# A seven-product split for the last pair of tiles too, an earlier third h sum, and weight sums behind tile 0

## What was changed

Four things differ. The last pair (`r` = 15) goes by seven products. The third h sum stands between the readings of P1 and P2 in VectorE's program, where it stood behind `red(a, 5)` and `variance`. The weight sums begin behind `quant_h` of tile 0: stages p = 0, 1, 2 now make 4, 6 and 6 of them, where they made 6, 6 and 4. GELU of the even quarters waits only for that quarter of the previous tile's `hbig` to be quantized, where GELU of sup 0 waited for all four. For the last pair the square of tile 29 also comes behind the four copies of tile 31, and `epi_b(30)` behind the reading of P4.

```diff
         def by_sevens(r):
-            return NPL <= r < NP - 1
+            return NPL <= r < NP
...
             def gelu(i, sup):
                 q.wait_ge(s_f, pf.index[i, sup] + 1)
-                if sup == 0 and i >= 1:
-                    q.wait_ge(s_hq, 4 * i)
+                if sup % 2 == 0 and i >= 1:
+                    q.wait_ge(s_hq, 4 * (i - 1) + sup // 2 + 1)
...
-                        if sup == 0 and i % 2 == 0 and p >= 2:
+                        if sup == (4 if i == NT else 0) and i % 2 == 0 and p >= 2:
                             square_second(2 * (p - 2) + 1)
...
-                if p < 3:
-                    weight_sum(6 * p)
+                if p in (1, 2):
+                    weight_sum(6 * p - 2)
...
-                if p < 3:
-                    weight_sum(6 * p + 1)
+                if p in (1, 2):
+                    weight_sum(6 * p - 1)
...
                 if win:
                     read_part(r, "P1")
+                    h_sum(r, 3)
                     read_part(r, "P2")
                 if early:
                     read_tile(2 * r, 0)
-                if plain:
-                    read_tile(2 * r, 0)
-                    read_tile(2 * r, 1)
-                    epi_a(2 * r, rd[2 * r, 1])
...
-                if win:
-                    h_sum(r, 3)
                 if a < NT:
                     red(a, 6)
-                if p < 3:
-                    weight_sum(6 * p + 2)
+                if p in (1, 2):
+                    weight_sum(6 * p)
...
                 if a < NT:
                     quant_h(a)
+                if p == 0:
+                    weight_sum(0)
...
                 if p < 3:
-                    weight_sum(6 * p + 3)
+                    weight_sum(6 * p + 1)
...
                 if p < 3:
-                    weight_sum(6 * p + 4)
+                    weight_sum(6 * p + 2)
...
                 if p < 3:
-                    weight_sum(6 * p + 5)
+                    weight_sum(6 * p + 3)
...
                 if win:
                     read_part(r, "P4")
                     epi_a(2 * r + 1, rd[r, "P4"])
-                if plain:
+                if r == NP - 1:
                     epi_b(2 * r)
-                    read_tile(2 * r + 1, 0)
-                    read_tile(2 * r + 1, 1)
-                    epi_a(2 * r + 1, rd[2 * r + 1, 1])
...
-            mm2(NT - 2, 0)
-            mm2(NT - 2, 1)
+            product(NP - 1, "P1")
+            product(NP - 1, "P2")
             for sup in range(8):
                 transp_behind(NT, sup)
-            mm2(NT - 1, 0)
-            mm2(NT - 1, 1)
+            for name in PNAMES[2:]:
+                product(NP - 1, name)
```

More of the change, by code:

```diff
@@ L1157, in vector_prog @@
                 early = 0 <= r < NPL
-                plain = r == NP - 1
                 if r >= 1:
@@ L1177, in vector_prog @@
                     h_sum(r, 2)
-                if p < 3:
-                    weight_sum(6 * p + 1)
+                if p in (1, 2):
+                    weight_sum(6 * p - 1)
                 if p >= 2:
                     final(2 * p - 4)
+                if p >= 2:
                     final(2 * p - 3)
```

## The program it belongs to

```python
# attention: b = 8, n = 4096, d = 1024
encR = einsum('bnd,de->bne', x, R)
scores = einsum('bnd,bmd->bnm', encR, x) + causal_mask
x = layernorm(x + softmax(scores, axis=2) @ x)
# bitlinear: ternary weights, 8-bit absmax activations per row
def bitlinear(x, W, b):
    w_scale = clip(mean(abs(W)), EPS); Wq = clip(round(W / w_scale), -1, 1) * w_scale
    x_scale = clip(max(abs(x), -1), EPS); xq = clip(round(x * 127 / x_scale), -128, 127) * x_scale / 127
    return einsum('bnd,hd->bnh', xq, Wq) + b
h = gelu(bitlinear(x, W1, b1))            # 1024 -> 4096
out = layernorm(x + bitlinear(h, W2, b2)) # 4096 -> 1024
```

## The kernel as it stood

| | before |
|---|---|
| median of 3 runs | 1645.87 us |
| profiled execution | 1645.11 us, span 1643.6 us on its slowest core (1638.7 to 1643.6) |
| PE busy | 1544.0 us (94%) |
| VectorE (DVE) busy | 966.3 us (59%) |
| ScalarE (ACT) busy | 669.7 us (41%) |
| granted TensorE clock, mean by core | 0.98 to 0.981 of full |
| chain that ended last | PE 73%, DVE 10%, issue 7%, DMA 6%, ACT 2% |

### One profiled run, no edit

How to read it: one execution, slowest core, us unless ns; L and a number is a source line. 1 busy time by engine, 2 the same in 40 slices (tenths; PEclk the granted TensorE clock), 3 DMA queues, 4 the chain that set the end, 5 groups by cost and what they waited for, 6 DMA issues and landing times.

```text
span 1643.6 us, 25834 instructions; the slowest of 8 cores (1638.7 to 1643.6 us)
## 1 busy us (share of the span) xinstructions
PE 1544.0 (94%) x8036; PEld 738.6 (45%) x8036; DVE 966.3 (59%) x2056; ACT 669.7 (41%) x1125; POOL 189.2 (12%) x301
## 2 busy tenths in 40 slices
PE   6878999999999999789999999999999999999995
PEld 3434454545445444334444444444444444444442
DVE  1323244453435544577776866877776787787752
ACT  1246554545424324334443344434444434444421
POOL 3111100010000001001111110111111111010101
PEclk9989999999999999999999999999999999999997
DMA  9946465766326559213222231331322223131101
GB/s 149 205 148 173 147 188 179 212 199 199 103 81 198 158 180 282 90 39 78 65 80 62 65 103 40 87 81 39 103 65 82 61 65 103 39 103 40 38 15 52
DMA packets 59462, 180.53 MB, mean 110 GB/s; under 512 B 6976, under 2 KB 15168, under 8 KB 59328
## 3 DMA queue, kind: packets, MB, share of 16 engines
q0 software_dynamic: 33552, 111.69, 26.3%
q1 hardware_dynamic: 21168, 50.41, 10.5%
q10 hardware_dynamic: 4608, 16.78, 2.5%
HBM read 147.39 MB, written 41.94 MB: 115 GB/s over the span
## 4 chain that ended last, share of the span: by engine, by line
PE 73%; DVE 10%; issue 7%; DMA 6%; ACT 2%; POOL 1%; DVEq 1%; ACTq 0%; POOLq 0%
PE bank L1421 19%; PE pav L1449 14%; PE pav L1360 13%; PE bank L1332 12%; PE pav L1461 5%; PE bank L1316 5%; DMA big<-enc 3%; DMA med<-w1t 3%; DVE stats L998 2%; PE bank L1390 2%; PE bank L1293 2%; DVE med L942 1%; PE bank L1413 1%; DVE stats L972 1%; DVE big L1120 1%
## 5 line engine op out<-in xcount | busy, mean ns | idle before, releaser
L1421 PE MATMUL bank<-big,med 128*128 128x512 fp8e4 x2048 | 476.8, 381 | 0.0
L807 ACT ACTIVATE big<-bank,stats 128x512 f32<-128x512 f32 x256 | 174.0, 691 | 365.1 <-PE bank L1421 350.1
L1421 PEld LDWEIGHTS bank<-big,med 128*128 128x128 bf16 x2048 | 194.6, 98 | 216.2 <-issue 18.9
L1332 PE MATMUL bank<-big,med 128*128 128x512 bf16 (+3 forms) x1152 | 251.5, 364 | 1.4 <-DVE med L880 1.4
L1360 PE MATMUL pav<-big,med 128*128 128x512 bf16 x1056 | 233.1, 379 | 0.8 <-ACT med L714 0.8
L998 DVE TENSOR_REDUCE stats<-big 128x1 f32<-128x512 f32 x256 | 170.1, 683 | 92.4 <-ACT big L807 75.4
L1449 PE MATMUL pav<-big 128*128 128x512 fp8e4 x832 | 189.0, 384 | 26.9 <-DVE big L1125 26.9
L727 ACT CAST med<-bank 128x1024 bf16<-128x1024 int8 x160 | 161.3, 1010 | 17.3 <-PE bank L1390 16.8
L1360 PEld LDWEIGHTS pav<-big,med 128*128 128x128 bf16 x1056 | 102.8, 98 | 121.3 <-issue 1.1
L1332 PEld LDWEIGHTS bank<-big,med 128*128 128x128 bf16 x1152 | 107.6, 98 | 104.1 <-issue 4.6
L900 DVE TENSOR_SCALAR_CACHE_REDUCE med<-bank 128x512 f32<-128x512 f32 x84 | 57.9, 691 | 154.2 <-PE bank L1332 149.6
(11 more groups left out here) (110 smaller groups left out, 1445.4 us busy)
## 6 DMA issues: line engine op xcount, KB each, us to landing
y1pre_h<-med ACTq DMA_DIRECT2D x32, 512.0 KB, 4.6
med<-w1t SPq DMA_DIRECT2D x32, 512.0 KB, 6.2
med<-w1t POOLq DMA_DIRECT2D x32, 512.0 KB, 4.7
med<-w2t POOLq DMA_DIRECT2D x32, 512.0 KB, 5.8
med<-w2t SPq DMA_DIRECT2D x32, 512.0 KB, 4.3
med<-y1pre_h POOLq DMA_DIRECT2D x32, 512.0 KB, 4.3
med<-enc POOLq DMA_DIRECT2D x32, 512.0 KB, 5.7
med<-b2b_i POOLq DMA_DIRECT2D x32, 512.0 KB, 7.4
```

Of the source, the lines that this page charges most:

```text
L807: q.activation(hbig(sup), bank[pf.slot[i, sup]][:, :], AF.Gelu, scale=s1c[:, i % 2:i % 2 + 1]).then_inc(s_g, 1)
L1332: mm = t.matmul(b[:, 0:w], encR(e)[:, 128 * (qi % 4):128 * (qi % 4 + 1)], efm(e, 512 * s, 512 * s + w), start=(e == 0), stop=(e == 7))
L1421: mm = t.matmul(bank[pf.slot[i, sup]][:, :], xf[:, 128 * d:128 * (d + 1)], w1tb(d)[:, 512 * sup:512 * (sup + 1)], start=False, stop=(d == 7))
```

## On the chip

The edit saved 1.6% of the run time.

The changed kernel takes 1619.66 us (median of 4 runs, 1619.14 to 1620.43), against 1645.91 us before in the same comparison: 26.25 us less, a ratio of 0.9841 with a 95% interval of 0.9824 to 0.9858.

What follows compares the result with a forecast made beforehand. The prediction took TensorE as busy nearly throughout the feed-forward part, stopping at one place of each pair. 1645.9 - 20.8 (pairs) - 4.5 (start) + 3.8 (end) = 1624.4 us; it predicted 1624.5 us, range 1618 to 1632.

Steps and rivals of the forecast that it cites:

- the step on which the prediction rested: Feed-forward pairs: P7 waits for the third h sum, 26.9 us in 12 waits; moving the sum up removes this wait.
- 13 pairs at 1.6 us: Feed-forward pairs: the net gain from the earlier third h sum, 13 x 1.6 = 20.8 us.
- 0.6 that come back: Each feed-forward pair: 0.6 us charged against the gain, when a transpose waits for a free bank.
- The mechanism named for this: Steady pairs: quantization, the fourth h sum and the copies behind it end up to a microsecond later; a transpose waits.
- 4.5 us for three weight sums: Start: three weight sums leave tile 0's chain, GELU waits for one quarter alone, and TensorE's stalls shrink by 4.5 us.
- the end (from the last half of `mm1` on) grows by 3.8 us: Last pair: a longer end, charged at 3.8 us; the pair saves 16 matmuls and gains nothing by it.
- The reason given: End: 64 matmuls (13.98 us) covered tile 31's quantization before; now 32 end near 1599 and P6 waits until about 1612.
- about 1612: End: the time in us until which P6 waits for copies, the square, h sums, final scalings and the reading of P1.
- the prediction had 3.5: End: 80 matmuls follow P6's wait, 3.5 us more than 64.
- 1 for `epi_b(30)`: End: `epi_b(30)` stands ahead of the last square, about 1 us.
- half of it cold: End before the change: the last 64 matmuls begin at 1612.67 and take 16.33 us, half of that cold.
- The largest term: Feed-forward pairs: the gain of 20.8 us over 13 pairs from the earlier third h sum.

## Afterwards

### Why the prediction was right, and where its sizes were off

**The main cause.** The kernel is 26.25 us faster because the third h sum no longer stands behind a GELU's maximum in VectorE's program. That maximum waits for ScalarE, while the sum's own inputs have long been there. Before, TensorE stood idle in front of the product that uses the sum for 2.2 to 2.5 us in each of 12 pairs, 26.9 us. With this sum alone moved, the kernel before ran at 0.9832 of its time; with this sum alone put back, the changed kernel took 1645.33 us, 0.9995 of before. This is the step on which the prediction rested, and it holds in both directions.

**Sums per pair.** The prediction took 13 pairs at 1.6 us (2.2 of the wait less 0.6 that come back), 20.8 us. The pairs by sevens gave 23.8 us, and 25.4 us with the sum alone moved. Three sizes were off. The count was wrong: 12 of the 13 pairs had the wait, since in the last one no further tile is prepared, fewer operations stand ahead of the sum, and it was early already; the waits were 26.9 us and not 28.6.

The term that was missing is the clock. On each of the 8 cores of the kernel before, two of the 12 products behind the wait (three on cores 2, 5 and 6) took 5.1 to 5.3 us where the others took 3.6, at a granted clock of 0.67 in the one shown below. That is some 1.6 us each, 3.2 us for two, on top of the 26.9 us. The changed kernel has no such product in this stage on any core. So 30.1 us went on a core with two, and 30.1 - 25.4 = 4.7 us came back, 0.4 us for each of 12 pairs; the prediction charged 0.6 for each of 13, 7.8 us. Against 20.8 us that is 1.7 us too much for the count, and 3.2 us too little for the clock and 3.1 us too little for what comes back: 25.4 us. The steady pair agrees: 58.18 us before and 56.28 with the sum alone moved, 1.9 us less against a wait of 2.2, so 0.3 us came back; some other pairs give back up to 0.4 us more. The mechanism named for this is in the trace, for 2.7 of the 4.7 us: the later quantization and fourth h sum hold back the first copy of the transposed tile, and a transpose then waits for its bank, 0.21 us in the pair shown. The other 2 us do not show as waits of that kind, and no run names their cause.

**The start.** The prediction took 4.5 us for three weight sums that leave tile 0's chain; tiles 0 and 1 take 5.0 us less (58.6 us, 63.5 before; on single cores 57.4 to 60.8). Three other runs with the same start took 58.6 to 59.3 us, so the gain is 4 to 5 us. With the sums alone put back they take 63.0 us, so these sums are the cause. The prediction called a wait of 4.42 us the largest there; the largest was one of 4.9 us for a GELU, and it fell to 0.9. It did not see that the moved sums cost 1.6 us later: with more of them in stage p = 2, VectorE is late in the first pair by sevens, and a product waits 0.61 us for it.

**The end.** The prediction said that the last pair gains nothing by the 16 matmuls it saves and that the end (from the last half of `mm1` on) grows by 3.8 us. It grew by 3.4 us against before, and with the last pair alone put back to four halves the end is 3.9 us shorter than with seven products. The reason given holds too. With four halves, 64 matmuls (14 us) run while the last tile is quantized; with seven products only 32 can, since the other five need data of the last tile. P6 started at 1581.90 on the slowest core, 9.1 us after the last transposes, behind a chain of copies, square, sums, scalings and a reading. With the two scalings (0.81 us each, with their small companions 2.2 us) put behind that reading, P6's wait fell from 9.1 to 6.9 us and the end by 2.5 us. Term by term, in medians of 8 cores: P6 began 1.6 us earlier than the last 64 matmuls did before (the prediction's "about 1612" makes it some 0.7), from there to the last matmul it took 3.7 us more (20.0 us, 16.3 before; the prediction had 3.5), and from the last matmul to the end 1.3 us more (15.9 us, 14.6; the prediction had 1 for `epi_b(30)`). The prediction also read the last 16.33 us before the change as "half of it cold"; the rows have 4.9 us of them at 0.51 and the rest at 1.00. No term of its sum rests on that.

**The finer GELU wait.** The prediction counted it within the 4.5 us of the start and gave it no term of its own. With it alone put back a steady pair took 56.29 us (56.30), so it is worth nothing there; in the steady pair the copy behind that GELU waits for the fourth h sum anyway. It is worth 1.7 us in the first pair by sevens, where the moved weight sums have made VectorE late, and at the start nothing that is told apart from the spread (59.5 us with it put back, 58.6 to 59.3 in four runs without).

**In sum.** 20.8 + 4.5 - 3.8 = 21.5 us was forecast, and 23.8 + 5.0 - 0.2 - 3.4 = 25.2 us is in the stages, of 26.25 measured. Direction and mechanisms were right. The largest term was 3 us too small in the changed kernel: it left out what a wait does to the clock behind it and charged too much for what comes back, and a count too high by one and the late cost of the weight sums took part of that away again. The three other parts of the change are together worth nothing: with the third h sum alone moved the kernel ran at 0.9832 of before, with all four changes at 0.9841.

### What to carry to other kernels

When the busiest engine waits for a short operation (here 1.22 us) of an engine that is busy 60% of the time, look at what stands ahead of that operation in its program: if its inputs have long been there, moving it up is worth the whole wait less what the displaced work gives back (here 26.9 us of waits and 3.2 us of lower clock, less 4.7), and the displaced work is found by following the next consumer (here a copy that waits for a later sum). What stands behind the moved operation may wait more coarsely than it needs, as that copy does by the code; that is the next place to look, and it was not tried. A form with fewer matmuls can lose where nothing covers its dependences: at the last tile, where five of the seven products hang on the last input, the form with 16 matmuls fewer cost 3.9 us. Part of that is the order of small operations and not the form: two scalings ahead of the chain cost 2.2 us, and `epi_b(30)` ahead of the last square 1.3 us. Whether seven products would win with both moved is open, since the scalings stand ahead of the last matmuls of the four halves too and were not moved there. In the middle of the pipeline a pair takes 56.3 us by seven products, where each of the two early pairs by four halves takes 57.6, with partly other work beside it. A wait of TensorE can also cost more than its own length, by the lower clock behind it. Price a start, a steady stage and an end separately, and by marks in the trace; of the six kernels in which one part was changed or put back, four lay within 0.3% of each other in total (0.9824 to 0.9848 of before), and the totals could not have told the parts apart.

### What the runs showed of the hardware

A wait of 2.2 us sometimes cost 1.7 us more behind it. Two products P7 of the kernel before, core 4, each behind the same wait:

```profile
923.10 3.61 PE L1449 MATMUL pav<-big 128*128 128x512 fp8e4 x16 [2.19 <-DVE big L1125]
...
981.27 5.30 PE L1449 MATMUL pav<-big 128*128 128x512 fp8e4 x16 [2.19 <-DVE big L1125]
```

The granted clock over the two, in the view by stretches (its last three numbers are the clock, and the share and rate of DMA):

```profile
923.10:926.60 3.50, 3.50 (x16) 1.46 (x16) 3.01 (x9) 0.00 (x0) 1.12 (x2) 1.00 0.89 204
...
981.30:986.50 5.20, 5.20 (x16) 1.86 (x17) 4.50 (x11) 0.00 (x0) 1.09 (x2) 0.67 0.85 189
```

Both had the same matmuls and the same wait ahead; only the second ran partly at the lower of the two levels (1.2 GHz). It happened twice in 12 on five cores and three times on cores 2, 5 and 6, at different pairs (near 860 us, near 977 or 1036 us, and near 1503 us). With the sum alone put back into the changed kernel the same was seen, once or twice on a core, at other pairs. In the kernels without the waits no product of this stage ran so, on any core. Why some of the waits are followed by the lower level and most are not, no run here shows.

TensorE's granted clock after the idle stretch at the end, slowest core, 1563 to 1602 us. The columns are the stretch, its length, the busy time of PE, PEld, DVE, ACT and POOL with the number of instructions, the granted clock, and the DMA share and rate:

```profile
1563.00:1570.00 7.00, 7.00 (x35) 3.27 (x34) 3.02 (x8) 0.59 (x1) 0.00 (x0) 1.00 0.00 0
1570.00:1581.80 11.80, 1.25 (x8) 0.59 (x6) 5.76 (x11) 4.90 (x6) 2.60 (x3) 0.66 0.03 11
1581.90:1587.40 5.50, 5.50 (x14) 1.93 (x15) 2.58 (x4) 0.00 (x0) 0.07 (x1) 0.50 0.42 165
1587.50:1602.00 14.50, 14.50 (x68) 6.42 (x66) 6.22 (x12) 1.15 (x2) 0.00 (x0) 1.00 0.01 1
```

The same place in the kernel before, core 4:

```profile
1606.00:1612.60 6.60, 1.33 (x9) 0.67 (x7) 3.23 (x10) 4.79 (x6) 2.13 (x3) 0.85 0.03 10
...
1612.70:1617.60 4.90, 4.90 (x12) 1.69 (x13) 1.43 (x7) 1.15 (x2) 0.71 (x2) 0.51 0.48 192
```

The clock stood at the upper level (2.4 GHz) in the dense products, fell while TensorE had only 8 short transposes in 11.8 us, was at half (1.2 GHz) for the first 5.5 us of P6 and full behind that. The kernel before had 6.6 us with little work at this place and 4.9 us at 0.51 behind it. So in these two executions a pause of nearly double the length cost about the same at the lower clock, some 2.4 and 2.75 us. The cost moves from one execution to the next as much: behind the same pause as before, the last 64 matmuls took 16.3 us in the kernel before and 15.3 us in the one with the sum alone moved (medians of 8 cores). The Trainium skill (TensorE: Matmul & The Clock Gate, Part 1: The HAM clock gate) says that the gate passes either half or all of the clock's pulses; these rows agree, with 0.50 and 1.00 in the stretches of dense matmuls, and values between them where a stretch holds both. The same page of the Trainium skill also says, in "Seeing it yourself", that three cores of a die with dense matmuls bring the clock to 13/16. In the executions profiled here all eight cores run dense matmuls, the granted clock is 1.00 in such a stretch, and 64 matmuls of 512 columns took 13.98 us, so for these executions the measurement decides against it.

A weight sum of 128x2048 fp8 elements took 2.28 us and an h sum of 128x2048 bf16 elements 1.22 us. The Trainium skill (VectorE: DVE Perf Modes, The perf-mode tier table) has 2293 ns and 1224 ns for a `tensor_tensor` of that size, the first for fp32 and the second for bf16. The traces agree for bf16, and fp8, which that table does not list, took what it has for fp32.
